# Fused attention and feed-forward layer on eight cores: the first normalisation of tiles 5 to 19 done by GpSimd instead of VectorE

**Profiler page.** The page is one execution under the profiler, slowest core; times in us unless marked ns, Lnnn a source line. Parts: engine busy times, 40 slices in busy tenths (PEclk is TensorE's granted clock), DMA queues, the critical chain, the costliest instruction groups (busy, mean ns, idle before and its releaser), DMA issues.

```text
span 716.6 us, 15819 instructions; the slowest of 8 cores (711.0 to 716.6 us)
## 1 busy us (share of the span) xinstructions
PE 605.1 (84%) x4593; PEld 326.1 (45%) x4680; DVE 542.9 (76%) x1092; ACT 534.1 (75%) x1060; POOL 276.4 (39%) x251
## 2 busy tenths in 40 slices
PE   0878889889889899998988999896977898798994
PEld 0434445445555554545555554453533343343441
DVE  3663688999989988889888889867459739839334
ACT  2125779979989989888988898988846493684874
POOL 3552031341341353574375356311063175254404
PEclk9999999999999999999999999998998899899997
DMA  6999789989889989899898978699833317350233
GB/s 154 176 193 165 140 158 173 155 177 167 139 168 171 140 173 174 153 169 178 170 166 175 171 129 165 141 250 284 194 118 78 129 36 229 119 177 27 91 118 118
DMA packets 202739, 111.21 MB, mean 155 GB/s; under 512 B 181408, under 2 KB 184736, under 8 KB 202272
## 3 DMA queue, kind: packets, MB, share of 16 engines
q1 hardware_dynamic: 197536, 95.52, 61.1%
q0 software_dynamic: 5120, 14.68, 14.2%
HBM read 62.99 MB, written 23.59 MB: 121 GB/s over the span
## 4 chain that ended last, share of the span: by engine, by line
PE 50%; DVE 17%; issue 10%; ACT 7%; DVEq 6%; DMA 5%; POOL 2%; ACTq 2%; SPq 0%; POOLq 0%
PE PS L545 20%; PE PS L608 7%; PE PS L699 6%; PE PS L730 5%; DMA wbig<-wqkv 4%; PE PS L629 4%; PE PS L742 3%; PE PS L538 3%; DVEq L894 2%; DVE sneg L791 2%; ACT Pn L995 2%; DVE tmpAB L772 2%; DVE tmpAB L769 2%; PE PS L757 2%; DVE PT L834 1%
## 5 line engine op out<-in xcount | busy, mean ns | idle before, releaser
L791 DVE CUSTOM_DVE_ANT_0 sneg<-PS,mqs 128x640 f32<-128x640 f32 (+1 forms) x272 | 215.9, 814 | 57.4 <-PE PS L608 54.7
L995 ACT ACTIVATE Pn<-sneg,nm 128x640 bf16<-128x640 f32 (+1 forms) x272 | 220.6, 813 | 18.8 <-DVE nm L791 18.7
L1161 POOL TENSOR_TENSOR kqnat<-tmpAB 128x512 bf16<-128x512 f32 x74 | 94.3, 1277 | 261.0 <-DVE tmpAB L772 257.8
L545 PE MATMUL PS<-wbig,xll 128*128 128x512 bf16 x730 | 173.5, 379 | 10.3 <-DVE tmpAB L772 8.6
L608 PE MATMUL PS<-kT,qEO 128*128 128x128 bf16 (+3 forms) x646 | 109.4, 274 | 9.1 <-DVE nm L791 8.3
L545 PEld LDWEIGHTS PS<-wbig,xll 128*128 128x128 bf16 x768 | 69.5, 98 | 82.7 <-issue 11.9
L608 PEld LDWEIGHTS PS<-kT,qEO 128*128 128x128 bf16 x656 | 53.8, 98 | 50.9 <-issue 20.1
L699 PE MATMUL PS<-wout_b,oTs 128*128 128x512 bf16 x257 | 61.1, 378 | 4.9 <-issue 2.3
L757 PE MATMUL PS<-wbig,xll 128*128 128x512 bf16 x250 | 59.6, 390 | 5.1 <-DVE sneg L892 4.6
L629 PE MATMUL PS<-v_nat,PT 128*128 128x64 bf16 x1344 | 61.6, 193 | 0.1
L769 DVE TENSOR_TENSOR tmpAB<-PS,sb_tabs 128x512 f32<-128x512 f32 x74 | 50.8, 687 | 13.4 <-PE PS L558 8.4
(11 more groups left out here) (100 smaller groups left out, 991.0 us busy)
## 6 DMA issues: line engine op xcount, KB each, us to landing
xb<-x_ext SPq DMA_DIRECT2D x20, 512.0 KB, 5.5
x2spill<-xb SPq DMA_DIRECT2D x17, 512.0 KB, 2.9
wbig<-wqkv POOLq DMA_DIRECT2D x12, 512.0 KB, 23.6
wbig<-wff SPq DMA_DIRECT2D x12, 512.0 KB, 5.4
kT<-x2spill SPq DMA_DIRECT2D x9, 512.0 KB, 7.0
out<-kT SPq DMA_DIRECT2D x9, 512.0 KB, 3.0
tmpAB<-x2spill SPq DMA_DIRECT2D x7, 512.0 KB, 6.4
v_nat<-x2spill SPq DMA_DIRECT2D x7, 512.0 KB, 8.7
```

What stands on the lines that cost most here:

```text
L545: last = pe.matmul(PSf[:, col:col + 512], xlt_part(t, c * 128, 128), wslice(base, c, lo, 512), start=(c == 0), stop=(c == 7))
L791: ve.tensor_tensor_reduce(out=sneg[:, dst + lo:dst + 640], in0=PSf[:, col + lo:col + 640], in1=mqs[:, mcol + lo:mcol + 640], scale=-0.125, ...
L995: sc.activation(Pn[:, dst + lo:dst + 640], sneg[:, src + lo:src + 640], AF.Exp, bias=nm[:, hc:hc + 1], scale=-1.0, accum_out=rs[:, hc:hc + ...
L1161: gp.tensor_tensor(dst[:, (i % 2) * 512:(i % 2) * 512 + 512], tmpA[:, toff:toff + 512], tmpB[:, toff:toff + 512], ALU.add).then_inc(S["nat ...
```

**Starting point.**

| | before |
|---|---|
| time, median of 3 | 717.68 us |
| profiled execution, its own time | 718.14 us |
| its span, slowest core (6) | 716.6 us |
| PE busy | 605.1 us, 84% |
| DVE busy | 542.9 us, 76% |
| ACT busy | 534.1 us, 75% |
| POOL busy | 276.4 us, 39% |
| chain that ended last | PE 50%, DVE 17%, issue 10%, ACT 7% |

**Computes.**

```python
def _layernorm(x, axis=-1, eps=1e-5):
    m = jnp.mean(x, axis=axis, keepdims=True)
    v = jnp.var(x, axis=axis, keepdims=True)
    return (x - m) / jnp.sqrt(v + eps)

# attention: 16 heads of 64, rotary positions, a causal window of 512 keys
#   qkv = x @ w_qkv; softmax over the window; out @ w_out
# feed-forward: r = sigmoid(xr @ W_r.T); k = relu(xk @ W_k.T)**2; r * (k @ W_v.T)
x = x + _layernorm(_L0_attn_ref(_layernorm(x), w_qkv, w_out))
x = x + _layernorm(_L0_ffn_ref(_layernorm(x), W_r, W_k, W_v, mu_r, mu_k))
```

**Change tried.** For t of 5 and more VectorE skips the normalisation. GpSimd does it in the same slot, after its rotary adds and ahead of its other work there: first a 128x1 product, minus mean times inverse deviation, a drain, and then x times inverse deviation plus that product, over 128x1024. VectorE's statistics of tile t wait until the normalisation of tile t-2 is done, since both use the same columns.

```diff
--- before.py
+++ after.py
@@ -927,12 +927,14 @@
                     t = tile_at(n, "stats1")
                     if t is not None:
                         ve.wait_ge(xsem(t), 16 * (t // XR + 1))
+                        if t >= 7:
+                            ve.wait_ge(S["xln"], t - 1)
                         ve.bn_stats(stat(st1, t, 0, 6), x_tile(t)[:, 0:512])
                         ve.bn_stats(stat(st1, t, 6, 6), x_tile(t)[:, 512:1024])
                         ve.drain()
                         ve.bn_aggr(stat(st1, t, 12, 2), stat(st1, t, 0, 12)).then_inc(S["mv1"], 1)
                     t = tile_at(n, "norm1")
-                    if t is not None:
+                    if t is not None and t < 5:
                         ve.wait_ge(S["rstd1"], t + 1)
                         if t >= 2:
                             ve.wait_ge(S["mm"], mm_no("x", t - 2))
@@ -1160,6 +1162,17 @@
                                 gp.wait_ge(S["mm"], mm_no("qt", t - 1) if t > QT0 else mm_no("kt", 1))
                             gp.tensor_tensor(dst[:, (i % 2) * 512:(i % 2) * 512 + 512], tmpA[:, toff:toff + 512],
                                              tmpB[:, toff:toff + 512], ALU.add).then_inc(S["nat"], 1)
+                    t = tile_at(n, "norm1")
+                    if t is not None and t >= 5:
+                        gp.wait_ge(S["rstd1"], t + 1)
+                        gp.tensor_scalar(stat(st1, t, 15, 1), stat(st1, t, 12, 1), stat(st1, t, 14, 1), -1.0,
+                                         ALU.mult, ALU.mult)
+                        gp.drain()
+                        gp.wait_ge(S["mm"], mm_no("x", t - 2))
+                        if t == 5:
+                            gp.wait_ge(S["xln"], 5)
+                        gp.tensor_scalar(xln[:, (t % 2) * 1024:(t % 2) * 1024 + 1024], x_tile(t), stat(st1, t, 14, 1),
+                                         stat(st1, t, 15, 1), ALU.mult, ALU.add).then_inc(S["xln"], 1)
                     t = tile_at(n, "nb2")
                     if t is not None:
                         gp.wait_ge(S["rstd2"], t - QT0 + 1)
```

**After the run.** The edit hardly moved the run time (+0.35%).

The kernel after takes 719.47 us (median of 16 runs) against 717.83 us before (16 runs): a ratio of 1.0035, 95% interval 1.002 to 1.0049. It is slower by about 2.5 us in the ratio. On the chip of the first four experiments the runs of every kernel, the one before too, fell into two groups, at 716 to 720 and at 725 to 731 us, with a few slower still, so that their ratios decide nothing, and three of the kernels were timed again later.

What follows compares the result with a forecast made beforehand. In attention, TensorE, VectorE and ScalarE are nearly full and wait in turn, TensorE carrying half the chain; five two-normalisation tiles give at most 2 us, half expected: 717.7 less 1.0, about 716.7 us, range 713.5 to 719.5.

Steps and rivals of the forecast that it cites:

- The drain and the signal in a tenth of a microsecond: GpSimd's moved normalisation: a tenth for drain and signal, tile ready about 297.8, 0.7 us before the transposes at 298.51.
- The worst case named: Attention's eight later tiles: GpSimd takes 2.4 us over the pass, transposes each wait 0.5 us, about 721 us.
- The tiles with two normalisations have more time to spare: GpSimd's pass there: more than 0.7 us to spare, deviation before 244.6 and transposes at 248.24.
- The new wait of VectorE's statistics: VectorE's statistics wait on a normalisation a tile and a half back, which costs nothing.
- What VectorE is given becomes a longer wait of its own, except in the tiles with two normalisations, worth 1.0 us: Attention: later tiles gain nothing; five two-normalisation tiles, where TensorE loses 0.41 us, give at most 2 us, half expected.
- The rival of a third of the saving in every tile, 713 to 714 us: Attention: saved time passes through the score buffers' loop at a third of its size in every tile; no separate chance given.

Runs made afterwards that it cites:

- the first four experiments: Kernel after: semaphore for the drain (0.9965), casts three slots later (0.9885); kernel before: casts three slots later (1.0045), VectorE's pass cut to 32 columns (0.9935); first-chip ratios.

**Why the prediction was wrong.**

The forecast was 716.7 us, 1.0 us less than before; measured was a ratio of 1.0035, 2.5 us more. **The main cause: the drain between GpSimd's small product and its wide pass does not return until the cast transfer (a weight that a DMA converts to bfloat16) that GpSimd issued a few microseconds earlier has landed.** On all eight cores, in each of tiles 12 to 17, the drain ended 0.12 us after that landing. With nothing changed but that drain, replaced by a semaphore, the gap between the two operations fell from 1.1 to 2.7 us in tiles 12 to 17 to 0.24 us, the attention stage ended 5.9 and 6.4 us earlier (522.1 and 521.6 us in two runs, against 528.0), and the kernel took 717.04 us against 718.32 before (ratio 0.9987, interval 0.9974 to 1.0).

Point by point:

- **The drain and the signal in a tenth of a microsecond.** This step failed. The forecast summed 0.29 us for the small product, at most 1.39 for the wide pass and a tenth for the rest, and found 0.7 us to spare before the transposes. The operations were rightly sized (0.27 and 1.19 us). The rest was 0.25 us where no transfer had been issued since the last drain, and up to 2.7 us behind one: in tiles 12 to 17 the wide pass started 0.32 us after the landing of the cast on every core. The transposes of these tiles then stood waiting for GpSimd, 0.24 to 2.2 us each. In tile 5, with no cast yet but 16 weight transfers behind it, the gap at the drain was 1.65 us and the transposes waited 1.4 to 1.5. The casts were in the program at slots 0 and 8 of each tile, two slots ahead of the new drain. The question "what has this engine started that a drain must wait for?" was not asked. The trace of the kernel before held a warning: a drain that GpSimd already had in the feed-forward stage stands in a gap of 3.44 us.
- **The worst case named.** It was a slower wide pass of 2.4 us, with a time of 721 us. The time that the transposes lost was of that kind (0.75 us a tile in tiles 12 to 17 by the periods, 26.03 against 25.28 us), but the cause was not: the pass took 1.19 us in nearly all tiles, and 1.45 at most on the eight cores.
- **The tiles with two normalisations have more time to spare.** Right, nearly everywhere. There the same drain also waited (6.2 us from issue to landing in tile 7 of one core), but in 38 of the 40 cases, five tiles on eight cores, the pass ended 0.5 to 1.5 us ahead of the transposes; in the other two TensorE waited 0.79 and 0.48 us for it. By the medians no period became longer. The new wait of VectorE's statistics cost nothing either: it is not in VectorE's list of waits.
- **What VectorE is given becomes a longer wait of its own, except in the tiles with two normalisations, worth 1.0 us.** The first half is right: with the semaphore, where VectorE is rid of the whole pass and TensorE does not wait for GpSimd, VectorE's wait for scores is 53.4 us against 42.8 before (medians of the cores), and the periods of tiles 12 to 17 are 25.30 us on average against 25.28. The size came out too, 0.9 us by that kernel's ratio, but its interval of 0 to 1.9 us is too wide to confirm it, and the reason given does not hold. The gain was to come from the 0.41 us that TensorE loses to ScalarE's late copy in the tiles with two normalisations. That wait is still 0.39 to 0.41 us there; two of the five periods (those ending in tiles 9 and 10) are shorter all the same, by 0.12 and 0.33 us, and why is not shown.
- **A gain that the forecast overlooked.** With VectorE's pass cut to 32 columns and nothing given to GpSimd, which takes 7.8 us from VectorE, the kernel took 716.48 against 717.5 us (ratio 0.9982, interval 0.9965 to 0.9998), and 0.5 us of it is a shorter wait of TensorE for VectorE ahead of tile 5's transposes (0.17 us instead of 0.67). The traces show no place for the rest of the 1.3 us, and the interval, 0.1 to 2.5 us, does not demand one.
- **The rival of a third of the saving in every tile, 713 to 714 us.** Shown wrong by both kernels: with the pass cut to 32 columns no period that ends in tile 6 or later moved by more than 0.04 us, and with the semaphore those of tiles 12 to 17 did not become shorter.
- **The rest of the kernel unchanged.** The forecast had said nothing of it, and it changed by 3 us. The gap at a drain that was already in the feed-forward stage, GpSimd's first, was 3.44 us before and 0.15 us after, since the added drains had already dealt with the 40 transfers that GpSimd issues (16 of weights, 24 casts). With one idle drain added to the kernel before, and nothing else, the kernel took 714.98 against 717.5 us (ratio 0.9954, interval 0.9934 to 0.9974). So the outcome is a sum of opposite terms: by the medians of the profiled cores 4.2 us lost in attention (with what VectorE's freed time gained already in it), 3.0 us given back behind it, 1.2 us net; the many timed runs say 2.5, with an interval of 1.4 to 3.5.

The pass on GpSimd by itself has no cost that these runs can tell: with the semaphore the kernel took 0.9987 of the time before (interval 0.9974 to 1.0), and the kernel in which VectorE's pass is cut to 32 columns and GpSimd does nothing more took 0.9982 (0.9965 to 0.9998). With the drain kept and the casts issued three slots later, so that none is in flight at a drain, it took 715.13 against 718.32 us (ratio 0.996, interval 0.9946 to 0.9974), about the same as the kernel before with only the idle drain. No run has both the semaphore and the idle drain.

The Trainium skill, "SBUF — State Buffer", section "SBUF: two separate sides", says that GpSimd and a VectorE operation in a two-port mode exclude one another on a shared port, the later one blocked until the other ends. By that rule the small product would be late in the tiles in which it meets VectorE's second normalisation. The trace agrees: timeline of the kernel after, 241 to 251 us, core 2.

```profile
244.66 0.81 DVE L814 TENSOR_SCALAR xl2a<-xb,st 128x1024 bf16<-128x1024 f32 x1
244.77 0.82 POOL L1168 TENSOR_SCALAR st<-st 128x1 f32<-128x1 f32 x1 [3.94 <-ACT st L981]
246.01 1.20 POOL L1174 TENSOR_SCALAR xll<-xb,st 128x1024 bf16<-128x1024 f32 x1 [0.41 <-issue]
```

A product of one column took 0.82 us instead of 0.27 and ended 0.12 us after VectorE's pass. In tiles 7, 8, 9 and 11 it took 0.76 to 0.83 us on all cores; in tile 10 it came ahead of VectorE's pass and took 0.26. By the medians no period of those tiles became longer. It is not the cause of the gap in tiles 12 to 17, where VectorE has no such pass and the product took 0.27 us.

**What to carry to other kernels.**

Before an engine that also issues DMAs gets a drain, look at what it issued last: order two of its own operations by a semaphore that the first one raises, which left a gap of 0.24 us here where the drain left one of up to 2.7. If a drain must stay, put one into a stretch in which the engine is idle, behind its last transfer, ahead of the place where someone waits for it. And when a change moves the time little, compare the stages: here 4 us lost in one and 3 us won in another would have passed for a small effect. When an experiment is to take work away from an engine, read from its trace how much went: here cutting a pass to 32 of 1024 columns took away 0.5 of its 0.8 us.

**What the runs showed of the hardware.**

- A drain on GpSimd waits for the transfers that GpSimd itself issued: in tiles 12 to 17 of the kernel after, on eight cores, the landing came 4.2 to 5.9 us after the issue, the drain ended 0.12 us after the landing, and the operation behind it started 0.32 us after the landing, in all 48 cases. With a semaphore wait at the same place and the same transfer under way, the gap was 0.24 us. It does not wait for another queue's transfers: in tile 18, with none of GpSimd's outstanding, a table load that SyncE had issued landed 0.7 to 1.1 us after the drain's end on the eight cores, and the drain took 0.37 us.
- A drain also takes time for each transfer issued since the drain before, landed long ago or not. Gap in which the drain stands: 0.25 us with none, 0.33 and 0.34 with one, 0.41 with two, 1.65 with sixteen (tile 5, on all cores); in the feed-forward stage 0.15 with none and 3.44 with forty. That is (1.65 - 0.25) / 16 = 0.088, (3.44 - 0.15) / 40 = 0.082 and (0.41 - 0.25) / 2 = 0.08 us for each. The sixteen were of 512 KB and 24 of the forty of 256 KB, so it goes by the number of transfers and not by their size. What GpSimd does in that time no trace shows.
